# Attention and expert layer on one core: key maxima 20 units ahead instead of 22, other slots for the auxiliary bank

## Chip, cores and metric

The kernel runs on one core of one Trainium2 chip. The metric is the device time of one launch in microseconds (us).

## What is computed

Input is x of shape (4, 1024, 128), float32. It is normalised once per row, and two branches are added to it:

```python
xn = layernorm(x)
out = x + attention(xn) + experts(xn)

# attention, 8 heads, low-rank queries and keys, one shared rotary-style part
c_q, c_kv = xn @ W_DQ + b_DQ, xn @ W_DKV + b_DKV
q = concat(c_q @ W_UQ + b_UQ, c_q @ W_QR + b_QR)      # per head
k = concat(c_kv @ W_UK + b_UK, xn @ W_KR + b_KR)
v = c_kv @ W_UV + b_UV
o = softmax(q @ k.T / sqrt(160)) @ v
attention = o.reshape(...) @ W_O + b_O

# experts, 8 of 128-512-128, the best 2 for each token
weights, chosen = softmax(top_2(xn @ gate_w))
experts = sum over the 2 of weight * (gelu(xn @ w1[e] + b1[e]) @ w2[e] + b2[e])
```

## The kernel before

**Blocks, units, slots.** Attention is cut into 16 blocks (`NBLOCKS`), each one of 4 heads by 512 queries. A block has 16 units (`BLOCK`): 8 key tiles of 128 keys by 2 pairs of heads, so there are 256 units (`UNITS`). One unit is a score tile of 128 keys by 1024 columns in one of two PSUM pairs `sc`; ScalarE turns it into `probs` (`exponentials`, L643), of which 8 buffers exist. Every engine walks through the same numbered slots, one unit a slot, with its own list of what it does in a slot (`slot(u)` on each). The engines are bound to each other by semaphores alone, so the written order is the order.

**TensorE in a slot.** `scores` (4 matmuls, L1173 and L1174), in every fourth slot `add_contexts` (16 matmuls into bank `cx`, L1187), one unit of `maxima` (2 matmuls, L1213), and what `aux_in_slot(u)` names (`fill`). The maxima of a block are needed before its scores, since they go into the exponent: `maxima(u + LEAD)` runs LEAD units ahead of the scores. So LEAD units of maxima run in a lead in front of unit 0 (slots -LEAD to -1), beside the projections of keys and queries (`beside`), and the last LEAD slots of the program have none. Where maxima stands within a slot depends on u % 4: ahead of the scores at 1, between their halves at 2, behind them at 0 and 3. Maxima of u >= 0 go to the bank pair `mx`, of which each half is written again as soon as VectorE has reduced it; in the lead `mx` and `sc[1]` alternate from unit 8 on.

**VectorE in a slot.** It reduces the maxima (L994 in the lead, L998 later), after the 16th unit of a block joins them (`mbest`, L1001), and reads what stands in the auxiliary bank (`read_aux(u - 1)`: `query_low` L951, `add_out` L974; `max_rows` L959). In slots 0 to 2 and 9 to 19 it also runs a piece of the routing of tokens to experts (`route`), whose counting matmuls are the use "counts" of the auxiliary bank in slot 8 (L1114, L1115).

**The auxiliary bank.** One PSUM bank, `aux`, serves in turn: "query" (absorbed query of one head, read by ScalarE L601, then by VectorE L951), "bias" (read by ScalarE L607), "max" (transpose of `mbest`, L1108, read by VectorE L959), "sums" (sums of exponentials, L1133, read by ScalarE L613), "out" (output projection of a block, L1140, read by VectorE L974). `fill` makes TensorE wait until the use before has been read (`aux_read`). The numbers of `mrow` and `bias_sb` then travel by four small DMAs each on SyncE's queue (L337, L331) into rows of the query tiles, which the next block's first scores wait for.

**GpSimd** adds the exponentials of most units into `psum` (L478), multiplies the finished context by the inverse sums (`scale_context`, L485), and issues the indirect DMAs that send tokens to their slots (L494, slots 24 to 119). The sums of block b on TensorE (slot 3 of block b + 1) wait for its adds.

**Experts.** Between blocks 7 and 8 (slot 128) TensorE runs 39 tiles of 256 tokens of the experts (L1254, L1264).

## Time and profile before

| | |
|---|---|
| median of 3 runs | 823.8 us (823.66 to 826.15) |
| the profiled execution's own time | 824.84 us |
| span of the profile | 823.0 us |
| TensorE busy | 778.3 us, 95% |
| VectorE busy | 559.7 us, 68% |
| ScalarE busy | 407.2 us, 49% |
| GpSimd busy | 587.4 us, 71% |
| granted TensorE clock, mean | 0.973 |

The profile is of one execution; 1.8 us of its own time lie outside the span. PE is TensorE, PEld its weight loads, DVE VectorE, ACT ScalarE, POOL GpSimd, SP SyncE. A busy TensorE is not one at its peak, and an idle engine costs time only where the others wait for it.

### The profile page before, as it was taken

What the parts mean: (1) busy time and instruction counts of PE and PEld (TensorE: products, weight loads), DVE (VectorE), ACT (ScalarE), POOL (GpSimd) and SP (SyncE); (2) the same over time, 40 slices, a digit from 0 to 9 for tenths busy, and PEclk for the clock granted to TensorE, in tenths of its full rate; (3) what the DMA queues carried; (4) which work ended last, traced back from release to release, by engine and by line L of the source; (5) the groups of instructions that cost most, each with busy time, mean ns of one, the idle gap of its engine ahead of it and who ended that gap; (6) DMA issues with size and microseconds to landing.
All of it is one profiled execution on the core that took longest, in us unless ns stands there. A gap on an engine that the chain in (4) does not pass through costs nothing.

```text
span 823.0 us, 12741 instructions
## 1 busy us (share of the span) xinstructions
PE 778.3 (95%) x4284; PEld 514.1 (62%) x4284; DVE 559.7 (68%) x1131; ACT 407.2 (49%) x606; POOL 587.4 (71%) x362
## 2 busy tenths in 40 slices
PE   6877889999999998989999999999999999999996
PEld 5544544656556565655899989966666665656543
DVE  5889879767666575757678888767667676766303
ACT  3452424655555554645444444454555555654661
POOL 2470552989999999996355555569879898897980
PEclk9896889999999999999999999999999999999998
DMA  9930000111111111113577777621301111000120
GB/s 252 200 91 2 2 0 2 48 44 47 43 52 56 40 50 37 54 31 89 157 214 224 216 212 218 189 42 40 54 14 38 30 41 28 15 14 3 41 65 27
DMA packets 62968, 62.12 MB, mean 75 GB/s; under 512 B 10551, under 2 KB 47287, under 8 KB 62871
## 3 DMA queue, kind: packets, MB, share of 16 engines
q1 hardware_dynamic: 48504, 43.54, 20.6%
q0 software_dynamic: 5696, 13.58, 6.4%
q10 hardware_dynamic: 8704, 4.20, 1.8%
q8 instruction: 35, 0.57, 0.3%
q14 instruction: 29, 0.24, 0.1%
HBM read 41.89 MB, written 18.88 MB: 74 GB/s over the span
## 4 chain that ended last, share of the span: by engine, by line
PE 84%; DVE 8%; issue 3%; DMA 2%; ACT 2%; SPq 1%; DVEq 0%
PE ps L1213 15%; PE ps L1173 14%; PE ps L1187 14%; PE ps L1174 14%; PE ps L1264 7%; PE ps L1254 6%; PE ps L1133 5%; PE ps L1097 2%; DVE mcol L998 2%; PE ps L1140 2%; DVE mcol L994 1%; DMA w_t<-w 1%; ACT probs L643 1%; PE ps L1065 1%; PE ps L1245 1%
## 5 line engine op out<-in xcount | busy, mean ns | idle before, releaser
L998 DVE TENSOR_REDUCE mcol<-ps 128x1 f32<-128x512 f32 x468 | 301.5, 685 | 165.1 <-PE ps L1213 164.1
L643 ACT ACTIVATE probs<-ps 128x1024 f32<-128x1024 f32 x256 | 258.3, 1027 | 243.4 <-PE ps L1174 233.4
L478 POOL TENSOR_TENSOR psum<-psum,probs 128x1024 f32<-128x1024 f32 x134 | 318.6, 2437 | 3.9 <-ACT probs L643 2.9
L1173 PE MATMUL ps<-q_hh,k_lh 128*128 128x512 f32 x512 | 209.4, 409 | 0.9 <-ACT probs L643 0.8
L1174 PE MATMUL ps<-q_l,k_h 67*128 67x512 f32 x512 | 204.5, 399 | 0.0
L1213 PE MATMUL ps<-k_lh,q_hh 128*128 128x512 f32 x512 | 178.7, 428 | 16.7 <-DVE mcol L994 7.1
L1213 PEld LDWEIGHTS ps<-k_lh,q_hh 128*128 128x128 f32 x512 | 93.8, 195 | 98.2 <-issue 71.3
L478 POOL TENSOR_TENSOR psum<-probs 128x1024 f32<-128x1024 f32 x32 | 77.8, 2443 | 87.3 <-PE ps L1133 50.4
L503 POOL DMA_INDIRECT y_of_tokens<-y_out,dst_of x78 | 75.1, 963 | 81.6 <-DVE y_out L936 69.8
L1187 PE MATMUL ps<-probs,ckv 128*32 128x512 f32 x1024 | 125.6, 607 | 1.0 <-ACT probs L643 1.0
L1173 PEld LDWEIGHTS ps<-q_hh,k_lh 128*128 128x128 f32 x512 | 98.3, 192 | 43.0 <-issue 14.1
L1174 PEld LDWEIGHTS ps<-q_l,k_h 67*128 67x128 f32 x512 | 98.2, 192 | 19.6
L596 ACT ACTIVATE h_t<-ps,w_t 128x256 f32<-128x256 f32 x156 | 61.1, 475 | 80.8 <-PE ps L1254 80.8
L1264 PE MATMUL ps<-h_t,w_t 128*128 128x256 f32 x312 | 73.8, 379 | 0.0
L494 POOL DMA_INDIRECT x_sorted<-stage,slot_of x64 | 63.0, 984 | 12.7 <-issue 7.3
L1254 PE MATMUL ps<-xgT,w_hl 128*128 128x256 f32 x468 | 68.4, 296 | 0.7 <-DVE xgT L909 0.2
L1187 PEld LDWEIGHTS ps<-probs,ckv 128*32 128x32 f32 x1024 | 27.0, 110 | 60.6 <-issue 57.4
L1254 PEld LDWEIGHTS ps<-xgT,w_hl 128*128 128x128 f32 x468 | 60.6, 190 | 5.9 <-issue 4.3
L1264 PEld LDWEIGHTS ps<-h_t,w_t 128*128 128x128 f32 x312 | 56.2, 190 | 6.0
L601 ACT ACTIVATE q_hh<-ps 128x512 fp32r<-128x512 f32 x64 | 38.0, 594 | 12.9 <-PE ps L1097 12.8
L951 DVE TENSOR_TENSOR q_l<-ps,q_hh 64x512 fp32r<-64x512 f32 x64 | 43.1, 673 | 0.0
L457 POOL TENSOR_SCALAR xn<-acc,mv,rstd 128x128 f32<-128x128 f32 x20 | 15.7, 796 | 29.1 <-DVE rstd L715 29.1
(149 smaller groups left out, 613.6 us busy)
## 6 DMA issues: line engine op xcount, KB each, us to landing
w_t<-w SPq DMA_DIRECT2D x39, 258.5 KB, 2.8
w_t<-w SPq DMA_DIRECT2D x39, 256.0 KB, 3.1
x_sorted<-zero_row SPq DMA_DIRECT2D x1, 5070.0 KB, 31.8
xg<-x_sorted SPq DMA_DIRECT2D x39, 130.0 KB, 2.6
stage<-x_normalised ACTq DMA_DIRECT2D x32, 128.0 KB, 2.1
acc<-y_of_tokens POOLq DMA_DIRECT2D x8, 512.0 KB, 5.8
packed_w<-reciprocals SPq DMA_DIRECT2D x15, 256.0 KB
acc<-x SPq DMA_DIRECT2D x4, 512.0 KB, 7.0
```

The lines of the kernel that those rows point to most:

```text
L478: pool.tensor_tensor(psum[:, pair, :], before, probs[:, u % PROBS, :], ALU.add).then_inc(pool_added, 1)
L494: pool.indirect_dma_start(out=xs_dram, out_offset=bass.IndirectOffsetOnAxis(ap=slot_of[:, k, t:t + 1], axis=0), in_=stage[:, t % STAGED, k ...
L503: pool.indirect_dma_start(out=y_dram, out_offset=bass.IndirectOffsetOnAxis(ap=dst_of[:, i % 4, a:a + 1], axis=0), in_=y_out[:, i % 4, a, : ...
L596: act.activation(h_t[:, i % 2, f * SLOTS:(f + 1) * SLOTS], ps[:, f * 512:f * 512 + SLOTS], ACT.Gelu, bias=w2_t[:, i % 3, FT * D + f:FT * D ...
L643: act.activation(probs[:, u % PROBS, :], sc[u % 2], ACT.Exp, scale=SCALE).then_inc(probs_ready, 1)
L998: dve.reduce_max(into[:, c:c + 1], mx[:, c * QC:(c + 1) * QC], AX.X).then_inc(max_done, 1)
L1173: pe.matmul(sc[u % 2][:, here], k_lh[:, at:at + P], q_hh[:, q, :], start=True, stop=False)
L1174: last = pe.matmul(sc[u % 2][:, here], k_h1[0:QS, at:at + P], q_l1[0:QS, q, :], start=False, stop=True)
L1187: last = pe.matmul(cx[h * DC:(h + 1) * DC, :], ckv[:, block_of(b)[0] * KT + kt, :], probs[:, unit % PROBS, h % 2 * QC:(h % 2 + 1) * QC], s ...
L1213: last = pe.matmul(place[:, c * QC:(c + 1) * QC], q_hh[:, q, tile], k_lh[:, at + c * QC:at + (c + 1) * QC], start=True, stop=True)
L1254: last = pe.matmul(ps[:, f * 512:f * 512 + SLOTS], w1_hl[:, i % 2, w, f * P:(f + 1) * P], xgT[:, i % 2, v, :], start=(w == v), stop=(w == 1))
L1264: last = pe.matmul(mx[:, 512:512 + SLOTS], w2_t[:, i % 3, f * P:(f + 1) * P], h_t[:, i % 2, f * SLOTS:(f + 1) * SLOTS], start=(f == 0), st ...
```

## The change

Four edits. LEAD goes from 22 to 20. The table of the auxiliary bank's uses is written anew, also for the last block. `scale_context(b)` on GpSimd goes from slot 14 of block b + 1 to slot 1 of block b + 2 (for block 14 it stays where it was). ScalarE runs one exponential on a spare cell at the end of the lead, so that the table of the exponential is loaded there and not in front of unit 0.

```diff
-LEAD = BLOCK + 6
+LEAD = BLOCK + 4
...
-    use = {1: ("query", b + 1, 3), 3: ("sums", b - 1, 0), 5: ("bias", b + 1, 0), 7: ("query", b + 2, 0),
-           10: ("max", b + 1, 0), 11: ("query", b + 2, 1), 13: ("out", b - 2, 0), 15: ("query", b + 2, 2)}.get(s)
+    use = {1: ("query", b + 1, 2), 3: ("sums", b - 1, 0), 5: ("query", b + 1, 3), 7: ("bias", b + 1, 0),
+           9: ("query", b + 2, 0), 12: ("max", b + 1, 0), 13: ("query", b + 2, 1), 15: ("out", b - 2, 0)}.get(s)
+    if b == NBLOCKS - 1:
+        use = {3: ("sums", b - 1, 0), 9: ("out", b - 2, 0), 15: ("out", b - 1, 0)}.get(s)
     if u == 8:
         use = ("counts", 0, 0)
-    if u == UNITS - 1:
-        use = ("out", NBLOCKS - 2, 0)
...
-                if u >= BLOCK and u % BLOCK == 14:
-                    scale_context(u // BLOCK - 1)
+                if u >= 2 * BLOCK and u % BLOCK == 1:
+                    scale_context(u // BLOCK - 2)
+                if u == UNITS - 2:
+                    scale_context(NBLOCKS - 2)
...
+                if i == LEAD - 1:
+                    act.activation(spare[:, 1:2], spare[:, 0:1], ACT.Exp)
```

Line numbers of the changed kernel are up to 4 higher than those of the kernel before. The first place is VectorE's order from the last maxima of the lead into slot 0. L994 is a reduction of the lead, L998 half a one of a later slot (two make a unit), L951 reads a query, the others are routing. Before:

```order
L994 TENSOR_REDUCE mcol<-ps 128x1 x3
L839 COPY tags<-packed_c 128x64
L813 TENSOR_REDUCE ctxn<-logits 128x32
L814 TENSOR_TENSOR w_t<-logits,ctxn 128x256
L818 TENSOR_TENSOR w_t<-w_t,packed_c 128x256
L819 TENSOR_REDUCE ctxn<-w_t 128x32
L820 TENSOR_TENSOR w_t<-packed_c,ctxn 128x256
L998 TENSOR_REDUCE mcol<-ps 128x1 x2
L951 TENSOR_TENSOR q_l<-ps,q_hh 64x512
L844 TENSOR_SCALAR w_t<-w_t 128x256
```

And VectorE at the same place now:

```order
L998 TENSOR_REDUCE mcol<-ps 128x1
L843 COPY tags<-packed_c 128x64
L817 TENSOR_REDUCE ctxn<-logits 128x32
L818 TENSOR_TENSOR w_t<-logits,ctxn 128x256
L822 TENSOR_TENSOR w_t<-w_t,packed_c 128x256
L823 TENSOR_REDUCE ctxn<-w_t 128x32
L824 TENSOR_TENSOR w_t<-packed_c,ctxn 128x256
L1002 TENSOR_REDUCE mcol<-ps 128x1 x2
L848 TENSOR_SCALAR w_t<-w_t 128x256
```

One reduction of the lead stands ahead of the first routing instruction where there were three, and the query's read has left slot 0.

The second place is TensorE in slots 7 and 8 of block 0, where the counting matmuls L1114 and L1115 (now L1118 and L1119) stand. Before:

```order
L1213 MATMUL ps<-k_lh,q_hh 128x512 x2
L1097 MATMUL ps<-xq,wq_abs 128x512
L1173 MATMUL ps<-q_hh,k_lh 128x512
L1174 MATMUL ps<-q_l,k_h 128x512
L1173 MATMUL ps<-q_hh,k_lh 128x512
L1174 MATMUL ps<-q_l,k_h 128x512
L1213 MATMUL ps<-k_lh,q_hh 128x512 x2
L1114 MATMUL ps<-w_t,packed_c 128x256
L1115 MATMUL ps<-w_t,packed_c 128x256
```

And the same slots on TensorE now:

```order
L1217 MATMUL ps<-k_lh,q_hh 128x512 x2
L1108 MATMUL ps<-xq,w_bias 8x512
L1177 MATMUL ps<-q_hh,k_lh 128x512
L1178 MATMUL ps<-q_l,k_h 128x512
L1177 MATMUL ps<-q_hh,k_lh 128x512
L1178 MATMUL ps<-q_l,k_h 128x512
L1217 MATMUL ps<-k_lh,q_hh 128x512 x2
L1118 MATMUL ps<-w_t,packed_c 128x256
L1119 MATMUL ps<-w_t,packed_c 128x256
```

The use of the bank ahead of the counts was a query (L1097) and is now a bias (L1108); everything else is the same.

The third place is TensorE from slot 11 to the contexts of slot 13, in a block of the steady part (block 2). Before:

```order
L1213 MATMUL ps<-k_lh,q_hh 128x512 [waits max_done,q_high]
L1213 MATMUL ps<-k_lh,q_hh 128x512 [waits max_done]
L1097 MATMUL ps<-xq,wq_abs 128x512 [waits aux_read]
L1173 MATMUL ps<-q_hh,k_lh 128x512 [waits probs_ready]
L1174 MATMUL ps<-q_l,k_h 128x512
L1173 MATMUL ps<-q_hh,k_lh 128x512 [waits probs_ready]
L1174 MATMUL ps<-q_l,k_h 128x512
L1213 MATMUL ps<-k_lh,q_hh 128x512 [waits max_done,q_high]
L1213 MATMUL ps<-k_lh,q_hh 128x512 [waits max_done]
L1187 MATMUL ps<-probs,ckv 32x512 [waits probs_ready]
```

And the same slots on TensorE now:

```order
L1217 MATMUL ps<-k_lh,q_hh 128x512 [waits max_done,q_high]
L1217 MATMUL ps<-k_lh,q_hh 128x512 [waits max_done]
L1177 MATMUL ps<-q_hh,k_lh 128x512 [waits probs_ready]
L1178 MATMUL ps<-q_l,k_h 128x512
L1177 MATMUL ps<-q_hh,k_lh 128x512 [waits probs_ready]
L1178 MATMUL ps<-q_l,k_h 128x512
L1217 MATMUL ps<-k_lh,q_hh 128x512 [waits max_done,q_high]
L1217 MATMUL ps<-k_lh,q_hh 128x512 [waits max_done]
L1112 MATMUL ps<-packed_w,mbest 16x128 [waits max_joined,aux_read]
L1191 MATMUL ps<-probs,ckv 32x512 [waits probs_ready]
```

The query between the maxima of slot 11 and the scores of slot 12 is gone, so two units of maxima stand one matmul closer together, and the transpose of the joined maxima (L1112) follows directly behind the second.

## Rows read from the trace of the kernel before

**Rows 1.** Windows: start:end, length, busy us of each engine, clock, DMA share, GB/s.

```profile
600.00:650.00 50.00, 50.00 (x278) 31.34 (x274) 34.99 (x59) 27.43 (x33) 43.01 (x21) 1.00 0.13 23
...
101.00:108.40 7.40, 5.66 (x25) 2.37 (x24) 1.91 (x4) 1.04 (x2) 6.73 (x3) 0.77 0.01 3
108.40:136.30 27.90, 24.53 (x101) 12.97 (x101) 26.69 (x60) 12.86 (x15) 7.06 (x3) 0.94 0.00 0
136.30:171.50 35.20, 35.19 (x194) 20.98 (x198) 27.58 (x46) 19.36 (x29) 30.91 (x17) 1.00 0.13 38
171.50:358.00 186.50, 179.59 (x994) 109.67 (x998) 121.42 (x202) 100.69 (x143) 174.20 (x106) 1.00 0.15 46
```

**Rows 2.** Timeline of GpSimd: start, duration, instruction, [idle before <- who ended it].

```profile
110.68 7.06 POOL L478 TENSOR_TENSOR psum<-psum,probs 128x1024 f32<-128x1024 f32 x3 [2.94 <-ACT probs L643]
...
174.39 2.45 POOL L478 TENSOR_TENSOR psum<-probs 128x1024 f32<-128x1024 f32 x1 [1.23 <-PE ps L1133]
399.03 1.00 POOL L503 DMA_INDIRECT y_of_tokens<-y_out,dst_of  x1 [14.75 <-DVE y_out L936]
```

**Rows 3.** Timeline of VectorE around slot 0 and in slots 9 to 19.

```profile
77.43 3.47 DVE L994 TENSOR_REDUCE mcol<-ps 128x1 f32<-128x1024 f32 x3
...
83.33 1.29 DVE L998 TENSOR_REDUCE mcol<-ps 128x1 f32<-128x512 f32 x2
...
108.41 1.29 DVE L998 TENSOR_REDUCE mcol<-ps 128x1 f32<-128x512 f32 x2 [5.14 <-PE ps L1213]
...
113.56 1.92 DVE L862 TENSOR_TENSOR tags<-tags 128x32 f32<-128x32 f32 x1
```

**Rows 4.** Timeline of TensorE in slots 1, 8 and 9.

```profile
84.16 1.30 PE L1213 MATMUL ps<-k_lh,q_hh 128*128 128x512 f32 x2 [1.77 <-DVE mcol L998]
...
100.95 0.63 PE L1213 MATMUL ps<-k_lh,q_hh 128*128 128x512 f32 x2
103.33 1.22 PE L1114 MATMUL ps<-w_t,packed_c 128*128 128x256 f32 x2 [1.75 <-DVE q_l L951]
...
105.33 2.61 PE L1187 MATMUL ps<-probs,ckv 128*32 128x512 f32 x16
```

**Rows 5.** Timeline of ScalarE around slot 0.

```profile
80.48 1.28 ACT L643 ACT_TABLE_LOAD   x1
81.78 1.02 ACT L643 ACTIVATE probs<-ps 128x1024 f32<-128x1024 f32 x1
87.21 1.02 ACT L643 ACTIVATE probs<-ps 128x1024 f32<-128x1024 f32 x1 [4.40 <-PE ps L1174]
```

**Rows 6.** Timeline of TensorE in block 9, a use of the bank between two maxima.

```profile
588.86 0.63 PE L1213 MATMUL ps<-k_lh,q_hh 128*128 128x512 f32 x2
589.33 0.39 PE L1097 MATMUL ps<-xq,wq_abs 128*128 128x512 f32 x1
590.50 0.64 PE L1213 MATMUL ps<-k_lh,q_hh 128*128 128x512 f32 x2
591.07 1.92 PE L1187 MATMUL ps<-probs,ckv 128*32 128x512 f32 x16
...
605.63 0.63 PE L1213 MATMUL ps<-k_lh,q_hh 128*128 128x512 f32 x2
606.15 0.49 PE L1097 MATMUL ps<-xq,wq_abs 128*128 128x512 f32 x1
```

**Rows 7.** Timeline of TensorE in block 14, no use of the bank between two maxima.

```profile
763.83 0.64 PE L1213 MATMUL ps<-k_lh,q_hh 128*128 128x512 f32 x2
...
765.25 0.87 PE L1213 MATMUL ps<-k_lh,q_hh 128*128 128x512 f32 x2
766.05 1.92 PE L1187 MATMUL ps<-probs,ckv 128*32 128x512 f32 x16
```

**Rows 8.** Timeline of SyncE's four small DMAs, and of VectorE's reader of them.

```profile
788.12 2.47 SPq L377 DMA_DIRECT2D sums<-sums_sb  x4
791.78 0.25 DVE L963 RECIPROCAL sums<-sums 128x16 f32<-128x16 f32 x1 [14.10 <-DMA sums<-sums_sb]
```

## Prediction

> **What bounds the kernel now.** I read the windows first, because the program has stretches with different limits; then, in each, the timeline of the engine that is never idle. In the second half of attention TensorE is busy for all of a window of 50 us at full clock [rows 1]: whatever TensorE waits for or does there costs its full time. So it is in block 1 (136.3 to 171.5 us). Between 171.5 and 358 us TensorE has 7 us of idle time and GpSimd sets the pace: its last wait for anybody before the experts ends at 174.39 us, the next comes at 399.03 us [rows 2]; in between its adds and indirect DMAs stand end to end, and small waits of TensorE vanish in the larger one for GpSimd's adds. From 108.4 to 136.3 us VectorE is the bound, 26.7 of 27.9 us busy with maxima and routing [rows 1]. Before that, around slot 0, the two bind each other: TensorE waits 1.77 us for a reduction [rows 4], and VectorE 5.14 us for TensorE's next maxima [rows 3]. So a gain ahead of 174 us moves GpSimd's whole chain, the experts and the rest forward by as much, if nothing new waits; a cost counts in block 1, and from block 7 on.
>
> **Two units fewer in the lead.** Three reductions of the lead take 3.47 us in front of slot 0's routing [rows 3], 1.16 us each. After them VectorE runs 2.5 us of routing and only then reduces unit 22 (83.33), for which TensorE waits. The routing now starts two reductions earlier: 2 x 1.16 = **2.3 us gained**. A query's read (L951) also leaves slot 0, about 0.6 us as the space it has elsewhere; but TensorE is the later one from there to slot 8, so I take nothing and keep 0.6 as the upper end. The maxima's DMAs must land before unit 0's scores, which come two units nearer; those scores may be late by 1.7 us before VectorE's routing, the bound, notices.
>
> **The bias ahead of the counts.** In slot 8 the counting matmuls wait until the bank has been read. Before, the use ahead of them was a query, which VectorE reads behind two reductions: the maxima start at 100.95, take 0.47 of TensorE (588.86 to 589.33 [rows 6]), and the counts start at 103.33 [rows 4]. That is 103.33 - 101.42 = **1.9 us** of idle TensorE, and VectorE idles behind it [rows 3]. Now a bias stands there, which ScalarE reads behind the exponential, some 1.7 us after it can start, while TensorE has 2.1 us of other matmuls: no wait. Bounds 0 and 1.9; I take 1.9, since VectorE has 5.14 us of idle time in front of 108.41 to give back. Behind the idle time the window's granted clock is 0.77 [rows 1], and 16 context matmuls take 2.61 us, against 1.92 elsewhere [rows 4, 6]. Without the idle time they should keep the higher level: **0.7 us**, bounds 0 and 0.7.
> From 108.4 on VectorE's list up to the sums in slot 19 has the same instructions as before, three query reads among them, so its 27.9 us stay. Gain at the sums of block 0: 2.3 + 1.9 + 0.7 = **4.9 us** (bounds 2.3 and 5.5).
>
> **Slot 11 without a use.** Two units of maxima with scores between them write the same two banks. With a use of the bank between them the starts are 1.64 us apart and nothing waits: maxima to contexts is 0.57 [rows 6]. In slots 7 and 8 of block 14, where no query is left to make, they are 1.42 apart, and maxima to contexts is 0.80 [rows 7]: the second half waited 0.23 us for its reduction. Before, slots 3, 7, 11 and 15 all had a use; now slot 11 has none, in every block. Price 0.23 us where TensorE sets the pace: blocks 1, 7 and 8 to 14, nine in all, **2.1 us**. In blocks 2 to 6 it is hidden by the wait for GpSimd, and in block 0 by VectorE. The transpose of the maxima stands directly behind that second half, so it pays no second wait.
>
> **The other places in the table.** Before, the query of slot 15 waits for VectorE's read of the output of slot 13: 0.52 against 0.47 after its maxima, and it takes 0.49 instead of 0.39 [rows 6], so 0.15 us. That goes. In its place the bias of slot 7 follows the query of slot 5, read by VectorE in slot 6 at the same distance: 0.15 comes. Net 0 from block 2 on, +0.15 in block 1. Block 14 loses the wait of [rows 7], as a bias now stands in its slot 7: -0.2. The output's move from between scores to behind maxima, and the transpose's, I cost at nothing (each under 0.1 of a matmul's start).
>
> **Two units more at the end.** The two units that left the lead now run in slots 10 and 11 of block 14, at 0.47 us of TensorE each: **0.9 us**. Behind them the last transpose has only one unit of scores to hide the reduction. The reduction of both halves is known 1.42 + 0.23 + 0.23 = 1.88 us after the maxima start [rows 7]; TensorE is there after 0.47 + 0.94 = 1.41. So 0.5 us of new wait, more with the join. In the last block the output of block 13 goes to slot 9: the same matmuls, nothing.
>
> **The scaling on GpSimd** takes its place behind four dispatches instead of two, still between the last add of one block and the first of the next: five scalings lie in GpSimd's chain from 174.39 to the last add of block 7, before and after. Nothing, unless an output waits for it; it comes some ten slots ahead.
>
> **The table load** of 1.28 us ends 0.02 us before the first exponential; but TensorE needs that one only for unit 2, and the second exponential starts 5.4 us later [rows 5]. Worth nothing, cover 4.4 us. The Trainium skill (ScalarE: Activation LUTs, What ACT_TABLE_LOAD costs) adds a drain of 1.38 us to each load; the trace shows none, as 80.48 to 81.78 is 1.30, and by either figure the sum is the same behind that cover.
>
> **Sum.** Costs: 2.1 + 0.15 - 0.2 + 0.9 + 0.5 = 3.5 us. Net 3.5 - 4.9 = **-1.4 us**: 824.84 goes to 823.4 for such an execution. The median of the runs is 1.0 below the profiled execution, so 823.8 - 1.4 = **822.4 us**. No change means here within 0.3%, or 2.5 us, of 823.8 (821.3 to 826.3).
>
> **Rivals.**
> (1) The closer maxima cost nothing in sum, because an added wait only uses up slack that TensorE finds again at the next exponential. For it: the price of 0.23 rests on the last block with maxima, which differs from the others. Against: TensorE has no idle time at all in the steady window [rows 1]. Then only the 0.9 and 0.5 remain: -3.5 us, **820.3**.
> (2) The counts are not what holds VectorE: the wait moves to the exponentials or contexts. Then 2.3 - 3.5: +1.2, **825.0**. Against it: the 5.14 us of idle time behind it.
> (3) The other side: the maxima's rows come late for the next block. They now leave two slots later. From slot 13's contexts to unit 0 of the next block TensorE has 1.9 + 3 x 1.4 + 0.2 + 0.8 = about 7.1 us; row, four issues of 2.47, and landing 1.19 after the last (788.12 + 2.47 to 791.78 [rows 8]) need about 5.1. It decides from 2.0 us of lateness on; at 0.5 us beyond it, eight blocks pay 4: **826.4**.
> (4) The change doesn't shift anything: GpSimd's chain starts by something other than the sums of block 1. Then the lead's gain is lost and the costs stay: +3.5, **827.3**. Against it: that chain's last wait is for exactly those matmuls, L1133 [rows 2].
> (5) VectorE's routing meets GpSimd's adds otherwise. L862 takes 1.92 us for 32 elements a partition while GpSimd adds [rows 2, 3]; one add is 2.4 us, so one more or one less such meeting is worth up to 2.4: **820.0 or 824.8**. The Trainium skill (SBUF — State Buffer, Who interferes with whom) says that a VectorE instruction with two SBUF inputs and a GpSimd instruction that reads SBUF exclude each other for a whole instruction. The trace agrees with this by L862. I expect the same meetings, as both engines' work moves together.
>
> **How the numbers follow.** Forecast 0.42, own range 821.2 to 823.8; (1) 0.28; (2) 0.10; (3) 0.07; (4) 0.04; (5) 0.09, half on each side. Faster: (1), half of (5) and 0.04 of the forecast's lower edge, 0.36. Slower: (3) and (4), 0.11. The same: the rest, 0.53. The range runs from half a microsecond or so under (1) and (5) to (2): 819.6 to 825.2.
>
> **What the profile after would show.** Slot 1's maxima 2.3 us earlier; counts directly behind slot 8's maxima, without idle time; VectorE's wait in slot 9 shorter by about 2.5, and its stretch of 27.9 unchanged; sums of block 0 at about 131.4; GpSimd's chain starting at about 169.8 and no wait in it; the maxima of slot 12 taking 0.80 to the next instruction; blocks of the second half of about 35.2 us instead of 35.0; the end 1.4 us earlier. It is wrong if the sums of block 0 come less than 3 us earlier, if the steady blocks are no longer than before, or if the first scores of a block wait for a DMA.

## Time and profile after: the result

The changed kernel takes 829.09 us (median of 8 runs, 827.51 to 832.78), the kernel before 823.97 us beside it (8 runs, 819.37 to 826.38). The ratio is 1.0071, 95% interval 1.0051 to 1.0090: **slower by 5.1 us**. The forecast was 822.4 us, with a range of 819.6 to 825.2 and no change as the likeliest; the time lies above the range.

The profiled execution of the changed kernel has a span of 825.7 us and its own time is 827.51, the fastest of its eight runs. Stretch by stretch, from the starts of the same instructions in both traces (the sums of a block are L1133 before, L1137 now), in us. A block's last contexts are counted as 1.85 us, to the start of what follows them, so the wait that the trace gives as 2.08 is 2.15 here:

| stretch | before | after | difference |
|---|---|---|---|
| start to the sums of block 0 | 136.30 | 132.82 | -3.5 |
| sums of block 0 to sums of block 6 | 221.59 | 222.12 | +0.5 |
| sums of block 6 to the end of block 7's contexts | 30.13 | 31.73 | +1.6 |
| TensorE's idle time in front of the experts | 0.00 | 2.15 | +2.1 |
| first transposes to first hidden layer | 4.80 | 6.47 | +1.7 |
| experts, up to the next contexts | 155.14 | 152.61 | -2.5 |
| up to the sums of block 8 | 31.53 | 31.79 | +0.3 |
| five steady blocks | 174.98 | 176.27 | +1.3 |
| sums of block 13 to 14, and 14 to 15 | 59.11 | 60.29 | +1.2 |
| tail | 9.42 | 9.45 | 0.0 |

The sum is +2.7, as the spans say. The profile after is 1.58 us under its median and that of before 0.87 above its own: 2.67 + 1.58 + 0.87 = 5.1. The row that misleads is the experts' -2.5: over the 17 profiles of this case this stretch took 152.6 to 157.3 us, and the changed kernel's is the shortest of all. 1.7 of the 2.5 us are one dip of TensorE's clock just behind the experts (granted clock 0.66 from 540 to 545 us before, 1.00 after), which 11 of the 17 profiles have and 6 have not, with either table. Without that row the others add up to +5.2. So the loss has three parts: the second half, as forecast (+2.8); the entry into the experts, not forecast (+3.8, with 1.6 more in block 7); and a smaller gain at the start.

That +5.2 and 5.1 agree so well is in part luck, as single profiles also differ at the start. The sums of block 0 stand at 136.30 us in the kernel before, and at 135.51 and 134.46 in two profiles of it that differ in nothing that should move them (the early loads and the small edits below); at 132.82 in the changed kernel, and at 133.98 and 132.84 in the changed kernel with the early loads and without the small edits. The gain at the start is 2 us or so by these, and 3.5 in the pair of the table.

**The start.** TensorE in the changed kernel (start, duration, instruction, idle time and who ended it):

```profile
78.10 0.76 PE L1177 MATMUL ps<-q_hh,k_lh 128*128 128x512 f32 x1 [0.88 <-DMA q_l<-mrow]
...
82.43 1.30 PE L1217 MATMUL ps<-k_lh,q_hh 128*128 128x512 f32 x2 [1.43 <-DVE mcol L1002]
...
99.11 0.59 PE L1118 MATMUL ps<-w_t,packed_c 128*128 128x256 f32 x2
99.54 0.59 PE L1119 MATMUL ps<-w_t,packed_c 128*128 128x256 f32 x2
100.07 1.93 PE L1191 MATMUL ps<-probs,ckv 128*32 128x512 f32 x16
...
104.59 0.50 PE L1101 MATMUL ps<-xq,wq_abs 128*128 128x512 f32 x1 [1.01 <-DVE w_t L860]
...
113.25 1.30 PE L1217 MATMUL ps<-k_lh,q_hh 128*128 128x512 f32 x2 [4.43 <-DVE mcol L1002]
...
114.69 3.11 PE L1191 MATMUL ps<-probs,ckv 128*32 128x512 f32 x16
```

Against [rows 4] the counts start 4.2 us earlier and have no idle time in front of them, and the contexts take 1.93 and not 2.61. Then come two waits: 1.01 us of a query for VectorE's read of the counts, and 4.43 for a reduction. VectorE and GpSimd in the same stretch:

```profile
102.46 1.29 DVE L1002 TENSOR_REDUCE mcol<-ps 128x1 f32<-128x512 f32 x2 [2.10 <-PE ps L1217]
105.89 1.29 DVE L1002 TENSOR_REDUCE mcol<-ps 128x1 f32<-128x512 f32 x2 [1.36 <-PE ps L1217]
...
107.70 2.37 DVE L864 TENSOR_SCALAR ctxn<-tags 128x32 f32<-128x32 f32 x1
110.49 1.89 DVE L866 TENSOR_TENSOR tags<-tags 128x32 f32<-128x32 f32 x1
118.33 1.29 DVE L1002 TENSOR_REDUCE mcol<-ps 128x1 f32<-128x512 f32 x2 [0.75 <-PE ps L1217]
```

```profile
88.78 4.82 POOL L478 TENSOR_TENSOR psum<-probs 128x1024 f32<-128x1024 f32 x2 [28.56 <-ACT probs L647]
93.52 18.80 POOL L478 TENSOR_TENSOR psum<-psum,probs 128x1024 f32<-128x1024 f32 x8
...
171.41 2.43 POOL L478 TENSOR_TENSOR psum<-probs 128x1024 f32<-128x1024 f32 x1 [1.78 <-PE ps L1137]
```

Before, GpSimd had a pause of 2.94 us in front of its last three adds [rows 2]; now its ten adds stand end to end from 88.78 to 112.32. Two of VectorE's instructions on 32 elements a partition take 2.37 and 1.89 us, and they end at 110.07 and 112.38, with an add each: the adds are 2.35 apart and end at 109.97 and 112.32. The windows, with the columns of [rows 1]:

```profile
102.46:132.80 30.34, 23.79 (x101) 13.25 (x99) 27.10 (x60) 12.70 (x15) 9.86 (x5) 0.94 0.00 1
171.50:358.00 186.50, 180.89 (x986) 109.13 (x988) 119.83 (x200) 100.19 (x142) 174.94 (x106) 0.99 0.15 46
600.00:650.00 50.00, 50.00 (x274) 31.11 (x266) 33.93 (x57) 26.70 (x32) 43.27 (x21) 1.00 0.15 26
```

VectorE's stretch from slot 9's maxima to the sums was 27.9 us and is 30.34: 1.36 and 0.75 us of it are new idle time, and VectorE is busy for 27.10 us and not 26.69. The 1.36 stand behind the query that waits for the counts to be read, the 0.75 behind contexts that take 3.11 us after TensorE's wait of 4.43.

**The entry into the experts.** SyncE's DMAs, first in the kernel before:

```profile
376.46 2.44 SPq L337 DMA_DIRECT2D q_l<-mrow  x4
380.26 0.37 SPq L346 DMA_DIRECT2D w_t<-w  x1
...
383.80 0.81 SPq L359 DMA_DIRECT2D xg<-x_sorted  x2
```

and in the changed kernel:

```profile
378.35 2.44 SPq L337 DMA_DIRECT2D q_l<-mrow  x4
382.15 0.37 SPq L346 DMA_DIRECT2D w_t<-w  x1
383.31 0.35 SPq L353 DMA_DIRECT2D w_t<-w  x1
384.42 0.34 SPq L346 DMA_DIRECT2D w_t<-w  x1
384.95 0.81 SPq L359 DMA_DIRECT2D xg<-x_sorted  x2
```

The experts' first loads stand behind block 7's four DMAs of the maxima, and these leave two slots later. The DMA that brings the first tokens, xg, is issued 1.15 us later, while TensorE arrives 1.35 us earlier. In the chain of waits of the changed kernel that DMA takes `384.95 3.74 DMA xg<-x_sorted`. TensorE there, before and then after:

```profile
388.02 0.44 PE L1245 MATMUL ps<-packed_w,xg 128*128 128x128 f32 x2
...
389.27 3.62 PE L1133 MATMUL ps<-probs,packed_c 128*32 128x512 f32 x32
```

```profile
388.82 0.41 PE L1249 MATMUL ps<-packed_w,xg 128*128 128x128 f32 x2 [2.08 <-DMA xg<-x_sorted]
...
390.04 5.31 PE L1137 MATMUL ps<-probs,packed_c 128*32 128x512 f32 x32
```

If the DMA took 3.74 us before too, its rows were there at 387.54, 0.48 us ahead of TensorE. 1.15 + 1.35 - 0.48 = 2.0 us late is what the row shows. The four DMAs leave 1.89 us later (378.35 against 376.46), and xg only 1.15, since in the kernel before SyncE waited 0.8 us there for the last of GpSimd's dispatches of tokens, and in the changed kernel it did not. How thin the slack is shows in two profiles with the transpose still in slot 10: TensorE comes to the experts 1.7 us earlier there than in the kernel before and waits 0.72 us (bias ahead of the counts) and 0.30 (small edits alone). Behind the idle time the same 32 matmuls take 5.31 us and not 3.62: TensorE ran at the lower of its two clock levels. It did so in block 7 as well, at the sums of block 6, before and then after:

```profile
357.89 1.06 PE L1133 MATMUL ps<-psum,packed_c 128*32 128x512 f32 x8 [2.51 <-issue]
358.75 1.93 PE L1133 MATMUL ps<-probs,packed_c 128*32 128x512 f32 x16
```

```profile
354.94 1.06 PE L1137 MATMUL ps<-psum,packed_c 128*32 128x512 f32 x8 [2.27 <-issue]
355.80 3.44 PE L1137 MATMUL ps<-probs,packed_c 128*32 128x512 f32 x16
```

**The steady part and the end.** TensorE in the changed kernel, slots 11 and 12 of block 9, the transpose of block 14, and the sums of two blocks in a row:

```profile
597.21 0.63 PE L1217 MATMUL ps<-k_lh,q_hh 128*128 128x512 f32 x2
598.63 0.86 PE L1217 MATMUL ps<-k_lh,q_hh 128*128 128x512 f32 x2
599.32 0.27 PE L1112 MATMUL ps<-packed_w,mbest 128*16 128x128 f32 x1
```

```profile
775.33 0.27 PE L1112 MATMUL ps<-packed_w,mbest 128*16 128x128 f32 x1 [0.52 <-DVE mbest L1005]
```

```profile
614.93 1.06 PE L1137 MATMUL ps<-psum,packed_c 128*32 128x512 f32 x8
650.17 1.06 PE L1137 MATMUL ps<-psum,packed_c 128*32 128x512 f32 x8
```

The maxima of slot 12 start 1.42 us behind those of slot 11 and take 0.69 to the transpose, against 0.47 where nothing waits [rows 6]; a block is 35.24 us long, and 35.02 in the kernel before; the last transpose waits 0.52.

### The profile page after: what moved, and what is told of

Read it like the earlier page. It is cut to its first block, busy times and chain, and to the rows that moved or that the text cites. A ratio compares the mean times of both kernels' runs of the same rounds, so it can differ in the third digit from the quotient of the medians.

```text
span 825.7 us, 12742 instructions
## 1 busy us (share of the span) xinstructions
PE 779.0 (94%) x4284; PEld 511.3 (62%) x4284; DVE 558.7 (68%) x1133; ACT 406.7 (49%) x607; POOL 587.1 (71%) x362
## 4 chain that ended last, share of the span: by engine, by line
PE 84%; DVE 8%; issue 2%; DMA 2%; ACT 2%; SPq 1%; DVEq 0%
PE ps L1217 16%; PE ps L1191 14%; PE ps L1177 14%; PE ps L1178 13%; PE ps L1268 7%; PE ps L1258 6%; PE ps L1137 5%; DVE mcol L1002 2%; PE ps L1101 2%; PE ps L1144 2%; DVE mcol L998 1%; PE ps L1069 1%; PE ps L1249 1%; PE ps L1277 1%; ACT probs L647 1%
```

## Experiments

All are timed against the kernel before on the same chip. A ratio has its 95% interval behind it.

### The experts' loads in front of block 7's DMAs

One edit on SyncE, made in the changed kernel and in the kernel before:

```diff
             for b in range(-1, EXPERTS_AT // BLOCK):
+                if b == EXPERTS_AT // BLOCK - 1:
+                    sp.wait_ge(routed, 1)
+                    load_w1(0)
+                    load_w2(0)
+                    load_w1(1)
                 in_block(b)
-            sp.wait_ge(routed, 1)
-            load_w1(0)
-            load_w2(0)
-            load_w1(1)
```

In the changed kernel:

> The changed kernel, with SyncE issuing the first weight loads of the experts (w1 of tiles 0 and 1, w2 of tile 0) ahead of its small DMAs of block 7 instead of behind them; nothing else. Theory A (the experts' first loads stand behind the four DMAs of the maxima, which now leave SyncE two slots later; TensorE waits 2.08 us for xg at 386.7 us and then works 1.7 us longer at a lower clock): the wait goes, the time falls by 3 to 4 us, to a ratio of about 1.002 to 1.003 to the kernel before. Theory B (the wait for xg is a wait for the last token dispatch or for the transfer itself, whatever is in the queue): no difference from the changed kernel, ratio about 1.007.

In the kernel before:

> The kernel before with the same move of the experts' first weight loads on SyncE, as a control. Theory A: TensorE reached the first transpose of the experts without a wait before, so nothing is to be gained: within 0.1% of the kernel before. Theory B, or a gain of early weights by themselves: clearly faster than the kernel before by 1 us or more.

Measured: 827.36 us, 1.0046 (1.0029 to 1.0064) for the changed kernel, and 824.83, 1.0004 (0.9988 to 1.0020) for the one before. SyncE and TensorE of the changed kernel with the edit:

```profile
379.51 2.46 SPq L337 DMA_DIRECT2D q_l<-mrow  x4
382.15 0.80 SPq L359 DMA_DIRECT2D xg<-x_sorted  x2
```

```profile
387.84 0.44 PE L1250 MATMUL ps<-packed_w,xg 128*128 128x128 f32 x2
```

The wait is gone and so is the low clock behind it: 4.79 us to the first hidden layer, as before. That settles where the wait came from. By the ratios the gain is 2.1 us (0.0025 of 824) and not the 3.8 of the trace. The rest stays open. The experts' stretch was 156.25 us in this profile and 152.61 in the changed kernel's, but 1.7 of that is the clock dip behind the experts, which this profile has and that one has not, and no profile can say that the time was given back there.

### The change without its small edits, and the small edits alone

The first run takes the scaling on GpSimd back to slot 14 and drops the spare exponential in the changed kernel; the second makes these two edits alone in the kernel before.

```diff
-                if u >= 2 * BLOCK and u % BLOCK == 1:
-                    scale_context(u // BLOCK - 2)
-                if u == UNITS - 2:
-                    scale_context(NBLOCKS - 2)
+                if u >= BLOCK and u % BLOCK == 14:
+                    scale_context(u // BLOCK - 1)
...
-                if i == LEAD - 1:
-                    act.activation(spare[:, 1:2], spare[:, 0:1], ACT.Exp)
```

> The changed kernel with two of its four edits undone: contexts scaled in slot 14 of the next block again, and the table of the exponential loaded in front of unit 0 again. Theory A (both are covered by other work): same as the changed kernel within 0.1%, ratio 1.006 to 1.008. Theory B (the scaling behind four dispatches, or the table load, disturbs the start or GpSimd's chain): 1 us or more faster than the changed kernel.

> Kernel before with only the two small edits of the change: contexts scaled in slot 1 of the block after next instead of slot 14, and the exponential's table loaded in the lead. Nothing is left out. My theory is that both are worth nothing: ratio 1.000, the sums of block 0 and the length of every stretch as before. The rival, from the changed kernel being 0.2% slower without them: up to 1.5 us faster, 822.5, with the gain either in front of the first contexts (table) or in GpSimd's chain (scaling).

Measured: 830.94 us, 1.0089 (1.0075 to 1.0103), and 822.52, 0.9996 (0.9979 to 1.0012). The small edits are not the cause of the loss, and are worth nothing that these runs can tell. In the kernel before with them every stretch from the sums of block 0 to those of block 15 but the experts' is as long as without, within 0.4 us. The sums of block 0 start at 134.46, 1.8 us earlier than in the kernel before, which I had not expected. 0.2 of it is there at the counts (103.12 against 103.33); the rest comes behind them, where the low clock of [rows 4] is missing (contexts 1.92 us and not 2.61). In the changed kernel the two edits move nothing there (132.84 without, 132.82 with them). So I take it for a difference of executions.

### Slot 11

Changed kernel, the maxima of slot 11 between the two halves of the scores and not behind them, without and with the early loads:

```diff
-                if u + LEAD < UNITS and u % 4 == 2:
+                between = u % 4 == 2 or (u >= 0 and u % BLOCK == 11)
+                if u + LEAD < UNITS and between:
...
-                if u + LEAD < UNITS and u % 4 in (0, 3):
+                if u + LEAD < UNITS and u % 4 in (0, 3) and not between:
```

> The changed kernel with the maxima of slot 11 between the two halves of its scores, as in slots of u % 4 == 2, instead of behind them, so that the maxima of slots 11 and 12 start 1.88 us apart and not 1.41. Theory A (the empty slot 11 costs 0.23 us in every block in which TensorE sets the pace): the steady blocks come back from 35.25 us to 35.0, and the whole gets 2 us faster than the changed kernel, ratio about 1.004 to 1.005. Theory B (the longer block comes from the output behind maxima or the bias in slot 7): blocks stay at 35.2 us or more, no gain.

> The changed kernel with both repairs: maxima of slot 11 between the score halves, and the experts' first weight loads ahead of block 7's small DMAs. If the two costs are separate and add, 2 us faster than the early loads alone: ratio 1.002 to 1.003. What then remains over the kernel before is the two units at the end (about 1.4 us) and a dip of the clock at the sums of block 6 (1.5 us), against 3.5 us gained ahead of block 1.

Measured: 830.08 us, 1.0077 (1.0052 to 1.0103), and 826.44, 1.0036 (1.0020 to 1.0051). The blocks stay at 35.25 us. Slot 11's maxima now follow slot 10's by 1.40 us (the reductions of slot 10 aren't done), and the wait moves to them:

```profile
599.97 0.63 PE L1217 MATMUL ps<-k_lh,q_hh 128*128 128x512 f32 x2
601.37 0.88 PE L1217 MATMUL ps<-k_lh,q_hh 128*128 128x512 f32 x2
```

A miss of mine: the second unit's place moves, but it starts as close behind the one before as it did in slot 12. Only in block 14, the last with maxima, is something gained, 0.3 us. The early loads gain 3.4 us here (1.0077 to 1.0036).

### The transpose in slot 12 alone

Kernel before, with LEAD 22, and only slots 10 to 12 as the change has them in effect (maxima read two slots later, slot 11 without a use); then the same table with LEAD 20, the small edits undone, and one query of the lead placed in it; then the first with the early loads.

```diff
-            10: ("max", b + 1, 0), 11: ("query", b + 2, 1), 13: ("out", b - 2, 0), 15: ("query", b + 2, 2)}.get(s)
+            10: ("query", b + 2, 1), 12: ("max", b + 1, 0), 13: ("out", b - 2, 0), 15: ("query", b + 2, 2)}.get(s)
```

> The kernel before, 22 units ahead, with two entries of the table moved: the transposed maxima from slot 10 to 12, and the query of slot 11 to slot 10. No gain in the lead, no units moved to the end. Theory A (slot 11 empty, and the maxima's DMAs two slots later ahead of the experts' first loads): steady blocks 35.2 us, TensorE waits about 4 us for xg at the experts with 1.7 us of low clock behind it, ratio 1.007 to 1.010. Theory B (what costs is the shorter lead, not the table): within 0.2% of the kernel before.

> The same table, with 20 units ahead (its second query moved into the shorter lead). Counts again follow a query. Theory A: against the run with 22 units it gains two reductions in the lead (2.3 us) and pays two units at the end (0.9 to 1.4), so 1 us or so faster than that, and TensorE's wait for xg is 2 us shorter or longer with it; ratio 1.006 to 1.009. Theory B (the shorter lead costs by itself): slower than the run with 22 units by 2 us or more.

> Kernel before with its maxima read two slots later (transpose in slot 12, a query in slot 11), which was 3.7 us slower, and now in addition with the experts' first loads issued ahead of block 7's DMAs. Nothing is left out. Theory A (the later DMAs of the maxima push the experts' loads back on SyncE's queue): TensorE's wait in front of the first experts, 1.88 us there, is 0, and the ratio falls from 1.0048 to about 1.0025, what is left being slots 11 and 12, 0.5 us in each of eight blocks less what blocks 2 to 6 hide. Theory B (the wait only takes the place of something else, and the time returns inside the experts): wait 0, but ratio still 1.004 to 1.005 and the experts' stretch longer by as much (it was 152.9 us).

Measured: 827.71 us, 1.0048 (1.0029 to 1.0067); 828.67, 1.0069 (1.0047 to 1.0092); 827.09, 1.0038 (1.0021 to 1.0055). TensorE in the first:

```profile
599.47 0.87 PE L1213 MATMUL ps<-k_lh,q_hh 128*128 128x512 f32 x2
600.43 0.28 PE L1108 MATMUL ps<-packed_w,mbest 128*16 128x128 f32 x1
```

Slot 12's maxima take 0.96 us here, where slot 11 also holds VectorE's read of a query, and a block is 35.50. The wait in front of the experts is 1.88 us with the transpose late, and 0.00 once the loads are early, so the later maxima alone make it, at either LEAD (1.93 in the second run). As in the first pair, the median gives back less, 0.8 us: my theory B's numbers (ratio still 1.004, experts 154.71 us instead of 152.86) fit better than A's. Its reason, that the time returns inside the experts, is not shown: 1.7 of the 1.85 us are again the clock dip behind them, which only the second profile has.

The second run, with LEAD 20, was forecast about 1 us faster than the first and isn't (1.0069 against 1.0048, the intervals overlap). It says something on the start, for it has the shorter lead and still a query ahead of the counts. TensorE and GpSimd:

```profile
100.03 0.70 PE L1116 MATMUL ps<-w_t,packed_c 128*128 128x256 f32 x2 [1.74 <-DVE q_l L953]
...
131.13 1.06 PE L1135 MATMUL ps<-psum,packed_c 128*32 128x512 f32 x8
```

```profile
105.75 7.05 POOL L480 TENSOR_TENSOR psum<-psum,probs 128x1024 f32<-128x1024 f32 x3 [1.64 <-ACT probs L645]
```

Its counts come 0.9 us later than in the changed kernel (99.11), and its sums of block 0 1.7 us earlier (132.82). It loses that again: its five steady blocks take 178.6 us, against 177.4 in the first run and 176.3 in the changed kernel.

### Bias ahead of the counts, and who holds VectorE

The kernel before with only the bias ahead of the counts, in block 0:

```diff
+    if u == 5:
+        use = ("query", 2, 0)
+    if u == 7:
+        use = ("bias", 1, 0)
```

> The kernel before (22 units ahead) with one edit: in block 0 alone the bias of block 1 and the first query of block 2 change places (query in slot 5, bias in slot 7), so that the counts of slot 8 follow a bias. Theory A (the step of the prediction: the counts waited 1.9 us for a query's read, and 0.7 us at a lower clock behind it): sums of block 0 come 1.9 to 2.6 us earlier and the whole is 1.9 to 2.6 us faster, ratio 0.997 to 0.998. Theory B (another wait takes its place, since VectorE and the exponentials bind there too): under 1 us earlier at the sums, ratio within 0.1% of 1.

Measured: 823.36 us, 0.9996 (0.9983 to 1.0009). The counts come 2.8 us earlier (100.5), the sums of block 0 only 1.8 (134.5), and even that is not clear of the spread: 134.46 is also what the small edits' profile has, with the query ahead of the counts. VectorE and GpSimd:

```profile
107.60 6.03 DVE L864 TENSOR_SCALAR ctxn<-tags 128x32 f32<-128x32 f32 x1
```

```profile
97.10 16.48 POOL L482 TENSOR_TENSOR psum<-psum,probs 128x1024 f32<-128x1024 f32 x7 [0.20 <-ACT probs L647]
```

One instruction on 32 elements takes 6.03 us and ends at 113.63, with GpSimd's adds (113.58). Next, that instruction is taken from VectorE, in this kernel and in the changed one with the early loads:

```diff
                     act.activation(first_w[:, 1, :], first_w[:, 0, :], ACT.Exp).then_inc(gap_exp, 1)
+                    act.wait_ge(gap_exp, 1)
+                    act.activation(ctxn[:, 0:NT], first_w[:, 1, :], ACT.Identity, bias=C["ones"][:, 0:1]).then_inc(gap_exp, 1)
...
-                    dve.wait_ge(gap_exp, 1)
-                    link(dve.tensor_scalar(best[0], first_w[:, 1, :], 1.0, None, ALU.add))
+                    dve.wait_ge(gap_exp, 2)
```

> Kernel before, with the bias ahead of the counts in block 0 as in the earlier experiment, and in addition the one instruction of VectorE's routing that took 6.03 us there (1 + exp over 32 elements) made by ScalarE instead, in slot 3, directly behind its exponential of the gap; VectorE's reciprocal then waits for that. Nothing is left out. Theory A (VectorE's instruction is held off as long as GpSimd adds stand end to end, and what is gained ahead of the counts is eaten there): with it gone VectorE's stretch behind the counts is about 5 us shorter less what the next one, the product of two tiles, then waits (0 to 2.4 us), the sums of block 0 start at about 131 us instead of 134.5 (136.3 in the kernel before), and the median is 3 to 5 us below the kernel before: 819 to 821. Theory B (the time is lost to something else behind the counts, TensorE's contexts or exponentials): sums stay at about 134, median at 823.5, as without this edit.

> Changed kernel with the experts' first loads issued ahead of block 7's DMAs (as in the earlier experiment, 827.4 us) and with 1 + exp made by ScalarE as in the run beside it. Nothing is left out. The changed kernel paid 2.4 us for that instruction in one profile and 4.8 in three. Theory A: the sums of block 0 start at about 130 to 131 us instead of 133 to 134, and the median is about 3 us under 827.4: 824 to 825. Theory B: no difference, 827.4. If the clock falls again at the sums of block 6 that is 1.5 us of it, not counted in either.

Measured: 823.17 us, 1.0006 (0.9989 to 1.0023), and 826.42, 1.0034 (1.0016 to 1.0052), the best of all kernels with the changed table. In the first the sums of block 0 started at 135.7 and not at the 131 of theory A: the wait moved to the next instruction but one:

```profile
109.06 5.90 DVE L867 TENSOR_TENSOR tags<-tags 128x32 f32<-128x32 f32 x1
```

```profile
96.13 18.78 POOL L482 TENSOR_TENSOR psum<-psum,probs 128x1024 f32<-128x1024 f32 x8
```

It ends at 114.96, GpSimd's last add at 114.91. It is not this instruction that is slow; VectorE does not get through while the adds follow each other. In the second it got through at the end of an add (2.00 us), and the sums of block 0 started at 130.7.

### The query behind the counts

The changed kernel, in block 0 with the query of slot 9 in slot 11; then with the early loads; then with ScalarE's 1 + exp as well:

```diff
     if u == 8:
         use = ("counts", 0, 0)
+    if u == 9:
+        use = None
+    if u == 11:
+        use = ("query", 2, 0)
```

> Changed kernel, in block 0 alone the query that stands in slot 9, directly behind the counts, goes to slot 11, which has no use. Nothing is left out. Theory A (that query is what the forecast missed behind the counts: TensorE waits 1.01 us until VectorE has read the counts, and VectorE idles 1.36 and 0.75 us behind it): both waits go, VectorE's stretch from slot 9's maxima to the sums of block 0 falls from 30.3 us to about 28.3, the sums start at 130.8 instead of 132.8, and the median is about 2 us under the changed kernel's 829.1: 827, ratio about 1.004. Theory B (VectorE is held off by GpSimd's adds, and ends that with GpSimd's last add wherever the query stands): the 1.01 us go, but VectorE's waits behind GpSimd grow by as much, sums at 132 to 133, ratio 1.006 to 1.007.

> The same, with the experts' first loads issued ahead of block 7's DMAs as well. Nothing is left out. Wait in front of the first experts 0 (2.1 in the changed kernel). With theory A of the run beside it: ratio about 1.0025 to 1.003, with theory B 1.004 to 1.005, as for the early loads alone (1.0046). This changes two terms of the loss of 5.1 us at once; what is left should be the second half, 2.8 us, and blocks 1 to 7, 0.6, less what the start gains.

> The same as the run beside it, with 1 + exp made by ScalarE as well. Nothing is left out. VectorE's waits behind GpSimd's adds in slots 10 and 11 were 2.5 us in sum with that edit and 3.9 to 4.6 without; sums of block 0 at about 129.5, and a ratio of 1.0015 to 1.003: this is the best candidate for a version not slower than the kernel before. If the waits only move to the next of VectorE's instructions, as they did for the kernel before with the bias first (5.90 us), nothing is gained against the run beside it.

Measured: 831.72 us, 1.0099 (1.0071 to 1.0126); 828.81, 1.0062 (1.0038 to 1.0086); 827.47, 1.0049 (1.0030 to 1.0068). Theory A fell: TensorE's 1.01 us and VectorE's 1.36 are gone, but the sums of block 0 start at 136.4, 134.3 and 136.9, later than in the five profiles of the changed table that have neither this edit nor ScalarE's (132.8 to 134.2). VectorE, GpSimd and TensorE of the first:

```profile
105.10 6.97 DVE L868 TENSOR_SCALAR ctxn<-tags 128x32 f32<-128x32 f32 x1
```

```profile
93.23 18.80 POOL L482 TENSOR_TENSOR psum<-psum,probs 128x1024 f32<-128x1024 f32 x8
```

```profile
117.19 0.38 PE L1116 MATMUL ps<-packed_w,mbest 128*16 128x128 f32 x1 [2.33 <-DVE q_l L959]
```

VectorE comes to the instruction 2.6 us earlier than in the changed kernel and is held 4.6 us longer, until 112.07, when GpSimd's adds end (112.03): three adds long. A wait for TensorE had only stood in the place of one for GpSimd. What sets the sums is when VectorE gets past this point: TensorE's long wait of slot 10 or 11 ends with it (at 113.25 us in the changed kernel, 116.35 before, 115.12 and 115.83 in the two kernels with the bias first, 114.63 and 111.10 in the changed one with early loads without and with ScalarE's edit), and from there the sums of block 0 follow 19.3 to 20.0 us later in all six, and in all other profiles but these three, where another wait follows (22.3 to 22.9). The edit also brought a cost of its own, 2.33 us of the transpose in slot 12 for the query's read, so that this run can't say what the query in slot 9 would be worth if VectorE were free. The early loads gain 3.0 us here; over the three pairs of the changed table that is 2.1, 3.4 and 3.0 us.

No version beats the kernel before. The four that are level with it (0.9996, 0.9996, 1.0004 and 1.0006) leave the table of all blocks but the first as it was.

## Why the prediction was wrong

**The step that was missing: what else stands in SyncE's queue.** Rival (3) looked at the maxima's DMAs alone and asked whether they are late for the next block's scores. Between blocks they never were. Only unit 0's scores wait for it, 0.88 us at 78.10 in the changed kernel, and VectorE runs on without idle time from 77.96 to slot 0's maxima, so that this costs nothing, as forecast. What stands behind them in the same queue was not asked, and once in the program that is the experts' weights and tokens. With 0.48 us of slack there, 1.15 us later on one side and 1.35 earlier on the other make 2.0 us of idle TensorE, and the low clock behind it 1.7 more. The forecast had no rows of this place. Its sentence that a gain ahead of 174 us moves the experts and the rest forward by as much held only "if nothing new waits", and here something did. This is shown: in the trace the early loads take away wait and low clock, and the late transpose alone brings the wait back, though not the low clock (first transposes to first hidden layer 4.77 us). In medians the early loads give back 2.1 to 3.4 us and not 3.8.

**Two units fewer in the lead, 2.3 us.** Slot 1's maxima start 1.73 us earlier, at 82.43, and not 2.3: in this profile VectorE's lead runs later than before, from its first reduction (29.72 against 29.29) to its last join (72.91 against 72.38). From slot 1 to slot 8's maxima TensorE needs 0.6 us less (16.2 against 16.8), the size of the query's read in slot 0 that I had left at nothing. That the two add up to the 2.3 of the forecast is luck.

**The bias ahead of the counts, 1.9 and 0.7.** The 1.9 was right: the counts are 4.2 us earlier, which is 1.7 + 0.6 + 1.9. The contexts take 1.93 and not 2.61, and the counting matmuls too had been slow at the low clock, which I left out: from the first of them to the contexts it was 2.00 us and is 0.96. So slot 9's maxima reach VectorE 5.95 us earlier (102.46 against 108.41). But that low clock belonged to one execution of the kernel before. In its profile with the early loads, with a wait of 1.74 us ahead of the counts (1.75 before), the contexts stand at full clock:

```profile
105.22 1.92 PE L1188 MATMUL ps<-probs,ckv 128*32 128x512 f32 x16
```

Of the six profiles with a query ahead of the counts three have 1.92 there and three 2.61, 3.45 and 3.16. So the 0.7 was a term of the profile and not of the median.

**"So its 27.9 us stay": the step that failed.** The stretch became 30.34 us, and the gain at the sums 3.5 us instead of 4.9 (5.95 - 2.44). In four other kernels with this table the sums started at 132.8, 134.0, 134.2 and 133.4. I counted instructions and not what they meet. Before, TensorE's wait for the bank made a pause in the exponentials and so the pause of 2.94 us in GpSimd's adds. Taking the wait out closed the pause: ten adds of 2.35 us end to end, and VectorE comes to the same instructions while they run. In the changed kernel itself 1.36 of the 2.44 us are idle time of VectorE behind the query that waits for the counts to be read, 0.75 idle time behind the slow contexts, and 0.41 more busy time; the runs with that query moved showed that without it VectorE is held by GpSimd for longer still. This was half of rival (5), to which I gave 0.09 with "the same meetings, as both engines' work moves together". They don't move together: GpSimd, once its adds are end to end, can't come earlier, and VectorE that does waits longer. All 17 profiles fit: the six with a query ahead of the counts have a pause of 1.6 to 3.3 us in front of GpSimd's last three adds, and 31.1 to 33.0 us from the counts to the sums of block 0; the eleven with a bias there have no pause, and 33.7 to 38.0 us, but for the changed kernel with the early loads and ScalarE's 1 + exp (31.4). The Trainium skill (SBUF — State Buffer, Who interferes with whom) says of VectorE's two-port modes that whoever issues first has the ports shared with GpSimd for the whole instruction, and the other "fully blocks". The traces agree on the kind and not on the length: the holds end with the end of an add, but not always of the one that was running; 6.03, 5.90 and 6.97 us are two to three adds.

**Slot 11, 0.23 us a block.** Right in place and size: 0.69 against 0.47, blocks of 35.24 against 35.02. Nothing was lost in blocks 2 to 6; block 1 is 0.5 longer, 0.4 forecast. Block 7 paid nothing either: in the four profiles of the changed table where its clock stayed up, this stretch took 28.24 us to the last contexts' start against 28.28 before, and before, TensorE waits 0.26 us for ScalarE there. The forecast had put 0.23 on it.

**The end, 0.9 and 0.5.** Right: block 13 to 14 is 0.97 longer, and the last transpose waits 0.52. All of the second half cost 2.8 us; the forecast's own terms for blocks 8 to 14 and the end give 7 x 0.23 - 0.2 + 1.4 = 2.8.

**GpSimd's chain** starts at 171.41, 3.0 us earlier, and not at the forecast 169.8, since it follows the sums of block 1 (168.44 against 171.42); nothing waits in it, and the scaling and the table load are worth nothing, as forecast.

**The clock in block 7** was not forecast: 3.44 us for 16 matmuls instead of 1.93, and 1.6 us over the stretch. Low clock at this place is in five of the nine profiles with the changed table and in none of the eight others. The length of the idle time ahead of it is not enough of a reason (2.27 us here, 2.51 in the kernel before, at full clock), and the four kernels of the changed table with the full clock had 2.18, 0.83, 0.55 and 0.53 us of it. What decides it stays open.

The forecast's own terms as measured in this pair of profiles: start -3.5, block 1 +0.5, second half +2.8, so -0.2 in place of -1.4. The entry, 3.8, and the clock in block 7, 1.6, make it +5.2. Two steps failed, then: the stretch behind the counts was not fixed, and something new waited at the experts; the second is the one that took the time out of the range. Of the three signs of being wrong that the forecast named only one shows, unit 0's scores that wait for a DMA, and that one costs nothing; all three look at the terms that it had.

## What to carry to other kernels

When a change moves an instruction that issues DMAs, go down the issuing engine's queue to the one place where something else stands behind it, and compute the slack there from both sides: how much later it leaves and how much earlier its reader arrives. A wait that goes away upstream also takes away the pauses it made on other engines; where VectorE and GpSimd both work in SBUF, look for such a pause before taking VectorE's stretch as fixed. And where runs of one kernel differ by as much as the change, don't take a difference of two profiles for the result before each is placed within its own runs.

## What the runs showed of the hardware

A VectorE instruction on 32 elements a partition, 0.19 us when GpSimd is idle (the product L866, from 114.05, in the kernel before with the bias first), took from 1.89 to 6.53 us where it met GpSimd's adds of 2.35 us, and each of these holds ended within about 0.1 us of an add's end. RECIPROCAL on the same tiles was never held (0.33 to 0.36 us), nor were reductions out of PSUM (1.29 us for two).

The clock behind TensorE's idle time in front of the experts was low in all four profiles with 2.15 us or more of it (2.15, 2.17, 2.49, 2.62) and full in all thirteen with less, two of them with 1.88 and 1.93. It cost 1.4 to 1.7 us. This holds for that place alone: at the sums of block 6 2.51 us of idle time went with the full clock, and in front of the counts of block 0 the same 1.73 to 1.75 us with either level. Just behind the experts, between 540 and 545 us, the kernel before had a granted clock of 0.66 and the changed one 1.00. Such a dip is in 11 of the 17 profiles there and costs 1.7 us each time. That may be part of why one kernel's runs lie 5 to 7 us apart.
